# Powers of the poles in the head: squares on ScalarE, a reordered chain on VectorE, and one copy by DMA

**Trace summary.** One profiled execution on the slowest core, in us unless ns is written; L12 is line 12 of the kernel. 1 busy time (PEld: TensorE's weight loads), 2 busy tenths in 40 slices (PEclk: granted clock), 3 DMA queues, 4 the chain that ended last, 5 costly groups with the idle time before them and its releaser, 6 DMA issues.

```text
span 488.3 us, 10096 instructions
## 1 busy us (share of the span) xinstructions
PE 433.8 (89%) x3545; PEld 308.3 (63%) x3545; DVE 373.6 (77%) x701; ACT 287.1 (59%) x447; POOL 220.4 (45%) x404
## 2 busy tenths in 40 slices
PE   1548988996877999999999999999999999999875
PEld 0348888874754767666676766667676666656443
DVE  6999999966874878777787878778787877867245
ACT  1397888851135757555565756666565666565551
POOL 4015555535657273555547355463736556311011
PEclk9869999999989999999999999999999999999998
DMA  6980000005630214143322404232240423320011
GB/s 220 240 165 2 0 0 0 1 0 75 112 61 2 69 60 94 36 102 62 90 64 65 102 25 103 60 94 52 76 102 26 103 55 96 61 69 21 25 44 43
DMA packets 33515, 32.70 MB, mean 67 GB/s; under 512 B 4736, under 2 KB 30784, under 8 KB 33216
## 3 DMA queue, kind: packets, MB, share of 16 engines
q1 hardware_dynamic: 33024, 31.81, 27.2%
q10 hardware_dynamic: 448, 0.33, 0.7%
HBM read 5.87 MB, written 8.39 MB: 29 GB/s over the span
## 4 chain that ended last, share of the span: by engine, by line
PE 67%; DVE 19%; issue 5%; ACT 4%; DMA 2%; DVEq 1%; SPq 1%; POOL 0%; POOLq 0%
PE rest_ps L520 12%; PE max_ps L487 12%; PE exp_ps L503 11%; PE rest_ps L541 7%; PE rest_ps L573 6%; DVE region L1261 5%; DVE region L1253 4%; PE rest_ps L582 3%; PE rest_ps L469 3%; DVE neg_max L1308 3%; PE rest_ps L587 3%; PE rest_ps L564 2%; PE rest_ps L536 1%; PE rest_ps L547 1%; ACT arena L850 1%
## 5 line engine op out<-in xcount | busy, mean ns | idle before, releaser
L850 ACT ACTIVATE arena<-exp_ps 128x1024 f32<-128x1024 f32 x128 | 131.3, 1026 | 83.6 <-PE exp_ps L503 83.4
L1308 DVE TENSOR_REDUCE neg_max<-max_ps 128x4 f32<-128x1024 f32 x123 | 149.6, 1217 | 39.9 <-PE max_ps L487 39.7
L487 PE MATMUL max_ps<-k_stack,region 96*128 96x256 bf16 x492 | 75.1, 275 | 5.2 <-DVE neg_max L1308 3.4
L503 PE MATMUL exp_ps<-region,k_stack 99*128 99x256 bf16 x512 | 77.3, 273 | 1.7 <-ACT arena L850 0.9
L520 PE MATMUL rest_ps<-arena,tokens 128*17 128x256 f32 x1024 | 67.7, 382 | 2.3 <-ACT arena L850 2.3
L487 PEld LDWEIGHTS max_ps<-k_stack,region 96*128 96x128 bf16 x492 | 42.9, 98 | 33.1 <-DVE neg_max L1308 19.9
L991 POOL TENSOR_TENSOR region<-region 128x448 f32<-128x448 f32 x32 | 35.8, 1139 | 57.1 <-DVE region L1253 57.1
L503 PEld LDWEIGHTS exp_ps<-region,k_stack 99*128 99x128 bf16 x512 | 47.9, 97 | 17.4 <-issue 4.2
L541 PE MATMUL rest_ps<-wqkv_sb,h_feat 128*128 128x392 f32 x128 | 47.3, 497 | 0.2 <-DVE tokens L1344 0.2
L1058 POOL TENSOR_TENSOR arena<-arena 128x512 bf16<-128x512 f32 x15 | 17.3, 1155 | 62.1 <-ACT arena L878 62.1
L520 PEld LDWEIGHTS rest_ps<-arena,tokens 128*17 128x17 f32 x1024 | 23.5, 96 | 28.5 <-issue 14.5
(11 more groups left out here) (198 smaller groups left out, 726.0 us busy)
## 6 DMA issues: line engine op xcount, KB each, us to landing
region<-arena SPq DMA_DIRECT2D x94, 128.0 KB, 3.4
x_keep<-arena SPq DMA_DIRECT2D x16, 256.0 KB, 2.3
out<-h_all SPq DMA_DIRECT2D x15, 256.0 KB, 2.1
k_stack<-arena SPq DMA_DIRECT2D x94, 32.0 KB, 3.0
h_all<-in_xh SPq DMA_DIRECT2D x1, 2048.0 KB, 11.1
h_all<-in_xh SPq DMA_DIRECT2D x2, 1024.0 KB, 17.3
arena<-region SPq DMA_DIRECT2D x2, 512.0 KB, 8.2
arena<-h_feat SPq DMA_DIRECT2D x1, 448.0 KB, 6.0
```

Of the source, the lines that this page charges most:

```text
L487: last = pe.matmul(dst[:, i, SEQ * t:SEQ * (t + 1)], q_stack[b % STACKS][0:STACK, n, P * t:P * (t + 1)], k_stack[b % STACKS][0:STACK, j, : ...
L503: last = pe.matmul(exp_ps[:, i, SEQ * t:SEQ * (t + 1)], k_stack[b % STACKS][0:KROWS, j, P * t:P * (t + 1)], q_stack[b % STACKS][0:KROWS, n ...
L850: act.activation(probs[g % 2][:, 2 * half:2 * half + 2, :], exp_ps[:], ACT.Exp, scale=SCALE) \
L1308: dve.tensor_reduce(neg_max[b % 2][:, :, :, g, c].rearrange("p t i -> p i t"), src[:].rearrange("p i (t k) -> p i t k", t=TT), AX.X, ALU.m ...
```

**Starting point.**

| | before |
|---|---|
| time, median of 3 runs | 493.01 us (490.65 to 493.96) |
| time of the profiled execution | 490.72 us |
| its span | 488.3 us |
| PE busy | 433.8 us (89%) |
| DVE busy | 373.6 us (77%) |
| ACT busy | 287.1 us (59%) |
| POOL busy | 220.4 us (45%) |
| span until the generating loop's first products | 31.91 us |

**Reference program.**

```python
def _L0_tok_ref(log_dt, inv_A_real, A_imag, B_ri, C_ri, L):   # H=256, N=64, L=256, C_ri = x (16,256,64,2)
    dt = jnp.exp(log_dt)
    A = -jnp.exp(inv_A_real) + 1j * A_imag
    B = B_ri[..., 0] + 1j * B_ri[..., 1]
    C = C_ri[..., 0] + 1j * C_ri[..., 1]
    dtA = A * dt[:, None]
    dA = (1.0 + dtA / 2) / (1.0 - dtA / 2)
    C_term = C * B[None]
    log_dA = jnp.log(dA)
    V = jnp.exp(log_dA[:, :, None] * jnp.arange(L))
    K = 2.0 * jnp.einsum('chn,hnl->chl', C_term, V).real
    return K.astype(jnp.float32)
...
h = _L0_tok_ref(L0_tok_log_dt, L0_tok_inv_A_real, L0_tok_A_imag, L0_tok_B_ri, x, 256)
h = h + _L0_attn_ref(_layernorm(h, axis=-1), ...)
h = h + _L0_ffn_ref(_layernorm(h, axis=-1), ...)
```

**Patch.** Five of the seven squares get their first operation (the squares of both planes, `tmp_sq`) from ScalarE. VectorE signals through `powered` that a power is there, makes the imaginary plane meanwhile, and waits on `squares` for ScalarE. The order of VectorE's chain changes: each product of low powers now stands ahead of the next square, and the eighth power comes after all the low ones. One of ScalarE's two copies of the low powers becomes a DMA (`near_low`), issued ahead of the two `far_low` ones.

```diff
@@ sync
             sp.wait_ge(families, 1)
+            sp.dma_start(low[hi, :, first, :], low_own[lo]).then_inc(near_low, 16)
             for rows in (lo, hi):
                 sp.dma_start(low[rows, :, second, :], low_own[hi]).then_inc(far_low, 16)
@@ scalar
+            def squares_of(z, count):
+
+                act.wait_ge(powered, count)
+                act.square(tmp_sq, z).then_inc(squares, 1)
+
+            squares_of(w1_p, 1)
+            squares_of(w2_p, 2)
             act.wait_ge(prep_mm, 1)
             for k in range(2):
                 act.copy(wqkv_sb[:, k, :], exp_ps[:, k, 0:QKV + NE]).then_inc(prep_ev, 1)
+            squares_of(w4_p, 3)
             act.wait_ge(prep_mm, 2)
...
             act.wait_ge(families, 1)
-            for rows in (lo, hi):
-                act.copy(low[rows, :, first, :], low_own[lo]).then_inc(spread, 1)
+            act.copy(low[lo, :, first, :], low_own[lo]).then_inc(spread, 1)
+            squares_of(high_own[:, 2], 4)
+            squares_of(high_own[:, 4], 5)
...
             act.wait_ge(ld_c, 16 * 3)
-            act.wait_ge(spread, 2)
+            act.wait_ge(spread, 1)
+            act.wait_ge(near_low, 16)
             edges(0, 0)
@@ vector
+            def square_rest(dst, z, count):
+
+                put(dve.scalar_tensor_tensor(out=dst[:, 1, :], in0=z[:, 0, :], scalar=2.0, in1=z[:, 1, :],
+                                             op0=ALU.mult, op1=ALU.mult))
+                dve.wait_ge(squares, count)
+                return put(dve.tensor_tensor(dst[:, 0, :], tmp_sq[:, 0, :], tmp_sq[:, 1, :], ALU.subtract))
+
+            def ready():
+                dve.engine_nop().then_inc(powered, 1)
+
...
-            w2_at = square(w2_p, w1_p)
-            low1_at = product_inner(lw[:, :, :, 1:2], lw[:, :, :, 0:1], w1_p)
-            there(w2_at)
-            w4_at = square(w4_p, w2_p)
-            there(low1_at)
-            low2_at = product_inner(lw[:, :, :, 2:4], lw[:, :, :, 0:2], w2_p)
-            there(w4_at)
-            w8_at = square(hg[:, 1], w4_p)
-            there(low2_at)
-            low_at = product_inner(lw[:, :, :, 4:8], lw[:, :, :, 0:4], w4_p)
-            there(w8_at)
+            ready()
+            there(product_inner(lw[:, :, :, 1:2], lw[:, :, :, 0:1], w1_p))
+            there(square_rest(w2_p, w1_p, 1))
+            ready()
+            there(product_inner(lw[:, :, :, 2:4], lw[:, :, :, 0:2], w2_p))
+            there(square_rest(w4_p, w2_p, 2))
+            ready()
+            there(product_inner(lw[:, :, :, 4:8], lw[:, :, :, 0:4], w4_p))
+            dve.engine_nop().then_inc(families, 1)
+            there(square_rest(hg[:, 1], w4_p, 3))
             link(dve.tensor_scalar(hg[:, 1, 1, :], hg[:, 1, 1, :], -1.0, None, ALU.mult))
-            w16_at = square(hg[:, 2], hg[:, 1])
-            there(low_at)
+            there(square(hg[:, 2], hg[:, 1]))
+            ready()
+            product(hg[:, 3:4], hg[:, 1:2], hg[:, 2])
+            there(square_rest(hg[:, 4], hg[:, 2], 4))
+            ready()
             dve.engine_nop().then_inc(families, 1)
-            there(w16_at)
-            square(hg[:, 4], hg[:, 2])
-            there(product(hg[:, 3:4], hg[:, 1:2], hg[:, 2]))
-            dve.engine_nop().then_inc(families, 1)
-            square(g64, hg[:, 4])
             there(product(hg[:, 5:8], hg[:, 1:4], hg[:, 4]))
             dve.engine_nop().then_inc(families, 1)
+            there(square_rest(g64, hg[:, 4], 5))
             w128_at = square(g128, g64)
             there(w128_at)
             there(product_inner(gn[:, :, :, 3:4], gn[:, :, :, 1:2], g128))
             dve.engine_nop().then_inc(families, 1)
             dve.wait_ge(ld_c, 16 * 3)
-            dve.wait_ge(spread, 8)
+            dve.wait_ge(spread, 7)
+            dve.wait_ge(near_low, 16)
```

More of the change, by code:

```diff
@@ L216, in vit_block_kernel @@
         spread = sem("spread")
+        near_low, powered, squares = sem("near_low"), sem("powered"), sem("squares")
         multiplied = sem("multiplied")
@@ L794, in _ @@
             outer(second, hi)
-            act.wait_ge(spread, 17)
+            act.wait_ge(spread, 16)
             act.wait_ge(far_high, 32)
@@ L1255, in group @@
                 if isinstance(g, int) and g == 0:
-                    dve.wait_ge(spread, 12)
+                    dve.wait_ge(spread, 11)
                 for r, c in enumerate((ca, cb)):
@@ L1266, in _ @@
             group(1, 1)
-            dve.wait_ge(spread, 17)
+            dve.wait_ge(spread, 16)
             dve.wait_ge(far_high, 32)
```

**Predicted.** VectorE was taken as nearly always busy, ScalarE and the DMA queue level with it, ScalarE releasing the loop. The loop starting 0.3 us earlier, of 493 us, gave 492.7 us, range 490.3 to 494.8 us.

**Effect.** Change in run time: +0.68%.

| | before | after |
|---|---|---|
| time, median (14 runs each) | 490.94 us (490.60 to 493.96) | 495.52 us (491.45 to 498.93) |
| ratio after to before | | 1.0068, 95% interval 1.0042 to 1.0095 |
| time of the profiled execution | 490.72 us | 491.91 us |
| its span | 488.3 us | 489.7 us |
| DVE busy | 373.6 us | 372.0 us |

The kernel became slower by 0.4 to 1.0%, and its times now spread over 7.5 us where before they spread over 3.4 us. The ratio is that of the means, without one disturbed execution after (498.93 us), and not the quotient of the two medians. The profiled execution after is the second fastest of its 14, so its span, only 1.4 us longer, is not the loss to be explained. Its head shows what the change did when the queue was kind.

A forecast was written before the change was run, and what follows sets the result against it.

The forecast's parts named there:

- what bounds the stage: Start of the generating loop: ScalarE and the DMA queue level with VectorE; ScalarE's last gain copy, at 34.05 us, releases it.
- 31.3 us forecast: End of VectorE's powers before the loop, expected some 0.5 us earlier than 31.80 us.
- the order of the queue: DMA queue before the loop: backlog, 2.2 us per 512 KB copy; new copy goes first, others land about 32.7 and 34.9 us.
- 34.9 us forecast: Landing of the second far copy, pushed back by the new one, just before VectorE's second group wants it (35.5 us).
- the landing at 30.5 us: New copy of low powers takes the first place in the DMA queue, where the first 512 KB copy landed before.
- the gain of 0.3 us: Start of the generating loop: ScalarE's gain copies end near 33.7 us instead of 34.05 us, so the loop starts earlier.
- the centre of 492.7 us: Whole kernel: the predicted time, with 0.3 us gained of 493 us.
- the upper bound of 494.8 us: Whole kernel: upper end of the predicted range, which began at 490.3 us.
- within 1%: Whole kernel: time after within 1% of the time before, chance 0.95; slower by over 1% had 0.03.
- a queue stall of 2 us: Ahead of the loop: extra 512 KB delays second far copy beyond 35.5 us, then the high powers; VectorE stalls 2 us.
- 495.2 us: Whole kernel: approximate time if the far copy and high powers come late and VectorE stalls.

**Why the prediction was wrong.**

**Main cause.** The copy of the low powers by DMA put a transfer with an unsteady landing on the path to the generating loop. The queue is still working off the input loads when the copy is issued; their last half landed anywhere from 25.9 to 30.6 us in eight profiles, and the copy, 2.7 to 5.0 us behind, between 29.9 and 33.9 us in the five that have it. ScalarE could use it from 29.3 us on, and VectorE needs it at about 31 us for the loop's first products. With the copy back on ScalarE and all else of the change kept, the kernel took 491.67 us against 492.08 us before (ratio 1.0014, 0.9986 to 1.0042), while the whole change gave 1.0068 (1.0042 to 1.0095) and in a second session 1.0118 (1.0070 to 1.0167). Why the input loads land so unevenly stays open.

**The loss is paid twice.** Where the copy landed at 33.9 us, TensorE's first group started 2.94 us later than where it landed at 30.9 us. In the idle time of 5.17 us the granted clock fell from 1.00 (2.4 GHz) to 0.50 (1.2 GHz), and the group took 6.01 us and not 3.81 us: another 2.20 us. The Trainium skill, "TensorE: Matmul & The Clock Gate", Part 1: The HAM clock gate, says that TensorE's clock has these two levels, that an idle engine falls to the lower one, and that the same kernel shows different numbers of slow matmuls from run to run. The traces here agree: 0.50 and 1.00, and a slow stretch near 140 us that lasted some 3.4 us in one profile and 6.8 us in another.

**Right: what bounds the stage.** The prediction said that ScalarE and the queue run level with VectorE, and that an earlier end of the powers by itself starts nothing. The powers ended at 31.17 us (31.80 us before, 31.3 us forecast), and the loop's gain products still started at 34.18 us (34.09 us before). It left out how level the two were: before the change VectorE's own first products ended at 34.01 us, ScalarE's last gain copy at 34.05 us.

**Right: the order of the queue.** It took the copy to stand behind a backlog and to push the far ones back. The second far copy landed at 35.4 us (34.9 us forecast). The Trainium skill, "DMA: Bandwidth & Descriptors", Queues, rings and completion order, says that each DMA engine takes the descriptors of one ring in order. The traces agree in this: the near copy, issued at 21.2 us or later, landed behind the last load in all five profiles that have it, and closer to it (2.7 us) once 352 KB between the two were taken out.

**Wrong: the landing at 30.5 us.** This is the step that failed. It was read from one trace, as 23.0 + 7.5 us of the first far copy, and used as a fixed time, with 0.8 us in hand before VectorE wanted the data. In the change's first profile it was 30.9 us; in others up to 33.9 us. Even 30.9 us left nothing to win: ScalarE stood idle for 1.67 us, and TensorE's first group started at 36.10 us, where with the copy back on ScalarE it started at 35.38 us. In the kernel before, a late queue hit only the far copies, wanted at 35.8 us: with only its warm-up matmuls earlier, its last load landed at 30.0 us in the profile and the second far copy at 36.0 us, and the first group still started on time (35.97 us). From this step came the gain of 0.3 us, the centre of 492.7 us and the upper bound of 494.8 us, which the median of 495.52 us passed.

**Luck in the centre.** The forecast took 0.3 us off 493.01 us, the median of three runs; over 14 runs the kernel before takes 490.94 us. That error of 2.1 us pointed the same way as the loss and hid part of it. The change did stay within 1% of the time before, as was thought likely, but with the sign reversed.

**Half right: the way it could go wrong.** The prediction named a queue stall of 2 us and 495.2 us, close to the measured time, but through the far copy in front of the second group, and as unlikely. It was the near copy in front of the first group, and, by the times, the usual case. The 495.2 us do not come out of its terms (493.01 + 2 is 495.0 us), and they lay outside its own range. The clock's share was not in it.

**Not settled.** The transfer alone, without the squares and the new order, gave 1.0038 (1.0008 to 1.0068), and in the same session the whole change gave 1.0118 (1.0070 to 1.0167). The two intervals do not overlap, though the change has only four runs there; against its first ratio of 1.0068 (1.0042 to 1.0095) they do. So the transfer alone may not bring the whole loss, while all else without it brings none that the times show (1.0014). A joint effect is possible: the change's warm-up matmuls end about 1 us earlier, and this may leave TensorE nearer to losing its clock when the copy is late. No run shows it: ten more warm-up matmuls did not bring the time back (497.11 us, four runs), and the earlier warm-up without the transfer cost nothing that the times show (ratio 1.0000, 0.9976 to 1.0023). One of the ten runs without the transfer still took 497.34 us, and none of the executions above 496 us, of any kernel, was profiled.

**What to carry to other kernels.**

Taking a copy from an engine and giving it to a DMA queue swaps a duration that hardly varies (the copy left on ScalarE took 1.90 us in both profiles of the change) for a landing that depends on all that is queued ahead. Before doing so, find what the queue is still draining, and ask for a margin in several executions, not in one trace. If the data are needed the moment that they could land, leave the copy on the engine, or move loads that nobody needs yet behind the transfer. The first gave 491.67 us here and the second 493.33 us, too close for the times to tell apart (ratios 1.0014 and 1.0022). And when times spread wider after a change while the profile looks the same, take a second profile: the first may be the lucky one.

**What the runs showed of the hardware.**

- Input loads issued at the same time (6.6 us) landed from 25.9 to 30.6 us in different executions, at a DMA share of 0.78 to 1.32 in every 2 us from 8 to 28 us; VectorE's instructions up to there repeat within 0.1 us for one kernel.
- An issue behind others can take longer itself: the third 512 KB copy in a row held the issuing queue for 1.90 us, the first for 0.70 us and the second for 0.61 us; over the five profiles with three such copies, the third took 1.79 to 2.00 us.
- A square on ScalarE costs what it costs on VectorE (0.42 against 0.43 us for 128x256 values), and the hand-over was cheap: ScalarE's first square began at 12.41 us, 0.10 us after VectorE's last operation had ended (12.31 us).
- The length of TensorE's idle time does not by itself tell whether its clock falls: with 3.45 us of idle time before the first group the clock was at 1.00 and the group took 3.81 us; with 2.43 us, in the kernel before with the early warm-up, the clock was at 0.51 and the group took 5.44 us.
